# Two fused transformer layers: a second batch's chunk loaded by columns, the first phase's transfers reordered, the decayed context sum computed later

**Profile.** How to read it: one execution, slowest core, us unless ns; L and a number is a source line. 1 busy time by engine, 2 the same in 40 slices (tenths; PEclk the granted TensorE clock), 3 DMA queues, 4 the chain that set the end, 5 groups by cost and what they waited for, 6 DMA issues and landing times. The chain is left out here.

```text
span 1132.4 us, 12781 instructions
## 1 busy us (share of the span) xinstructions
PE 949.9 (84%) x4623; PEld 478.2 (42%) x4623; DVE 656.0 (58%) x1235; ACT 408.9 (36%) x716; POOL 108.1 (10%) x131
## 2 busy tenths in 40 slices
PE   4799999999947799999985877537998769999994
PEld 2334443444414455555531333224454336444443
DVE  6677656766644244355326798848899746222225
ACT  2322222222222657555434877423343331111110
POOL 2000000000020000000001002550000000233320
PEclk8899999999978899999976998768999879999997
DMA  9956886678007011200002000044000034222226
GB/s 348 378 192 233 319 311 225 234 275 342 7 1 297 1 75 65 85 1 1 1 1 68 1 1 1 0 163 210 1 1 1 1 121 180 74 94 92 87 74 232
DMA packets 39503, 135.59 MB, mean 120 GB/s; under 512 B 8545, under 2 KB 8673, under 8 KB 30482
## 3 DMA queue, kind: packets, MB, share of 16 engines
q1 hardware_dynamic: 35618, 122.72, 28.4%
q0 software_dynamic: 3680, 12.06, 3.2%
q10 hardware_dynamic: 144, 0.00, 0.0%
HBM read 124.55 MB, written 10.23 MB: 119 GB/s over the span
## 5 line engine op out<-in xcount | busy, mean ns | idle before, releaser
L504 DVE SCALAR_TENSOR_TENSOR a_acc<-a_ctx,a_wcol,a_acc 128x1024 f32<-128x1024 f32 x96 | 123.3, 1284 | 3.4
L633 ACT ACTIVATE a_ctT<-a_ring 128x512 f32<-128x512 f32 (+1 forms) x104 | 60.4, 582 | 152.9 <-PE a_ring L681 140.5
L721 PE MATMUL a_out<-a_ctx,a_a 128*64 128x512 f32 (+1 forms) x416 | 108.0, 615 | 2.7 <-DVE a_a L542 2.7
L706 PE MATMUL a_en<-a_cT,a_xnT 128*64 128x512 f32 (+1 forms) x256 | 106.8, 516 | 0.7 <-issue 0.7
L706 PE MATMUL a_en<-a_ctT,a_xnT 128*64 128x512 f32 (+1 forms) x256 | 106.9, 516 | 0.0
L2195 PE MATMUL f_a<-exp_all,exp_raw 128*128 x184 | 86.5, 594 | 1.7 <-ACT exp_raw L2111 1.7
L893 DVE TENSOR_REDUCE b_nmax<-b_sc 128x1 f32<-128x512 f32 x64 | 41.2, 685 | 66.1 <-PE b_sc L1068 66.1
L681 PEld LDWEIGHTS a_ring<-ident,a_ctx 128*128 128x128 f32 x384 | 42.4, 146 | 84.8 <-issue 44.1
L681 PE MATMUL a_ring<-ident,a_ctx 128*128 128x128 f32 x384 | 65.3, 296 | 9.2 <-DMA a_ctx<-in_ctx 8.1
L967 ACT ACTIVATE b_wts<-b_sc,b_nmax 128x512 f32<-128x512 f32 x64 | 43.6, 692 | 20.4 <-DVE b_nmax L893 20.4
L1078 PE MATMUL b_ring<-ident,b_wts 128*128 128x128 f32 x256 | 37.6, 287 | 13.7 <-ACT b_wts L967 13.6
(11 more groups left out here) (385 smaller groups left out, 1758.3 us busy)
## 6 DMA issues: line engine op xcount, KB each, us to landing
a_ctx<-in_ctx SPq DMA_DIRECT2D x48, 1024.0 KB, 7.2
a_cT<-in_ctxT SPq DMA_DIRECT2D x24, 1024.0 KB, 9.7
exp_all<-in_mr SPq DMA_DIRECT2D x8, 1536.0 KB, 16.6
b_tern_raw<-in_f SPq DMA_DIRECT2D x4, 2048.0 KB, 7.5
exp_all<-yrows SPq DMA_DIRECT2D x8, 512.0 KB, 8.1
a_ctx<-in_ctx SPq DMA_DIRECT2D x16, 130.0 KB
xrows<-exp_raw SPq DMA_DIRECT2D x8, 256.0 KB, 2.0
out<-X SPq DMA_DIRECT2D x8, 256.0 KB, 2.4
```

Of the source, the lines that this page charges most:

```text
L504: ins = nc.vector.scalar_tensor_tensor(acc[rows], src, wcol[rows, i:i + 1], acc[rows], ALU.mult, ALU.add)
L633: nc.scalar.activation(ctT[:, n % 4, 0:m], ring[n % 2][:, 0:m], ACT.Copy).then_inc(s_tc, 1)
L706: last = nc.tensor.matmul(en[h * T:(h + 1) * T, 512 * c:512 * c + cols(c)], xnT[:, k, h * T:(h + 1) * T], rhs, start=(k == 0), stop=(k == ...
L721: last = nc.tensor.matmul(out[h * T:(h + 1) * T, :], a2[0:rows, p % 2, i, h * T:(h + 1) * T], ctx[0:rows, (2 * p + h) % 4, i, :], start=(i ...
```

**Starting point.**

- time before: 1130.0 us, median of 3 runs (1128.68 to 1133.87)
- profiled execution: 1134.12 us, span 1132.4 us
- busy in the span: TensorE 949.9 us (84%), VectorE 656.0 (58%), ScalarE 408.9 (36%)
- DMA: 135.59 MB, mean 120 GB/s
- `a_ctx` transfers of 1024 KB: 48, of `a_cT` 24

**Task.**

```python
# layer 0, x1 = layernorm(x), x2 = ctx
energy = jnp.einsum('bcn,bmn->bcm', x1, x2)
attn = jax.nn.softmax(energy, axis=-1)
attn = attn / (RENORM_EPS + attn.sum(axis=1, keepdims=True))
x_r = jnp.einsum('bcm,bmn->bcn', attn, x1_2)
t = x1 - (jnp.einsum('oc,bcn->bon', conv_w, x_r) + conv_b[None, :, None])
# then batch norm, relu and x1 + ...
...
# layer 1: kv = ctx, one decayed scan over the context, of which the mean is used
K = jax.nn.sigmoid(decay)
x = jnp.einsum('btd,ed->bte', kv, W_in) + b_in
s = K * s + x_t            # for each position t
summary = jnp.mean(einsum('btd,ed->bte', states, W_out) + b_out, axis=1)
```

**Change tried.** The odd batch's chunk 1 is laid out by columns on the host (`ctxO`) and loaded as well, 1 MB a pair more, so that its four transpose steps fall away; `cT` has four buffers. Its rows are loaded as before. The transfers of the first two pairs stand in a new, explicit order, with what the energies need first; the others follow a fixed pattern, and each rows transfer waits for its own chunk of the sum. The decayed sum of pair 0 begins in pair 1, and `SUMS` tells which chunks are added during which pair, `ROWS_OUT` after which step of TensorE a finished pair's sum is gathered. The decay's columns are computed during pair 0's energies and not before them.

```diff
-    cT = sb("cT", [P, 3, KC, 512])
+    cT = sb("cT", [P, 4, KC, 512])
...
+    TS = [0, 1, 2, 3, 8, 9, 10, 11, 12]
+    NT = len(TS)
+
+    PLACE = {(0, 0): 0, (1, 0): 1, (1, 1): 2, (2, 0): 3, (3, 0): 4}
+
+    def piece(p, c, h):
+
+        return 5 * p + PLACE[c, h]
+
+    SUMS = {1: ([(0, 0)], [(0, 1)], [(0, 2)], [(0, 3)]), 2: ([(1, 0)], [(1, 1)], [(1, 2)], [(1, 3)]),
+            3: ([(2, 0)], [(2, 1)], [(2, 2)], [(2, 3)]), 4: ([(3, 0)], [(3, 1)], [(3, 2), (3, 3)], [(4, 0)]),
+            5: ([(4, 1)], [(4, 2)], [(4, 3), (5, 0)], [(5, 1)]), 6: ([(5, 2), (5, 3)], [(6, 0)], [(6, 1)], [(6, 2)]),
+            7: ([(6, 3)], [(7, 0)], [(7, 1)], [(7, 2)])}
+    ROWS_OUT = {(1, 12): 0, (2, 12): 1, (3, 12): 2, (4, 11): 3, (5, 10): 4, (6, 8): 5, (7, 6): 6}
+
     def pe_order():
 
         for j in range(LEAD):
@@ -352,15 +367,19 @@
         for p in range(NP):
             for j in range(STEPS):
                 yield ("E", p, j)
...
-                if j + LEAD < STEPS:
+                if j + LEAD in TS:
                     yield ("T", p, j + LEAD)
                 if p >= 1 and j >= 4:
                     yield ("O", p - 1, j - 4)
+                if p == 0 and j in (7, 9):
+                    yield ("W", 0, j // 9)
+                if (p, j) in ROWS_OUT:
+                    yield ("S", ROWS_OUT[p, j], 0)
             for j in range(LEAD + 1):
                 if p >= 1:
                     yield ("O", p - 1, 9 + j)
                 if j == 0:
-                    yield ("S", p, 0)
+                    yield ("X", p, 0)
                     if p + 1 < NP:
                         yield ("N", p + 1, 0)
                 elif p + 1 < NP:
@@ -368,6 +387,7 @@
             yield ("A", p, 0)
         for i in range(MT):
             yield ("O", NP - 1, i)
+        yield ("S", NP - 1, 0)
...
             def rows(b, c):
 
+                p = b // 2
+                if p >= 2:
+                    sp.wait_ge(s_o, 4 * (p - 2) + c + 1)
+                    sp.wait_ge(s_acc, 4 * (p - 2) + c + 1)
                 if c < 3:
                     main = w["ctx"][b, 0:MF * P, :].rearrange("(p i) n -> p i n", i=MF)
                     sp.dma_start(ctx[:, b % 4, 4 * c:4 * c + 4, :], main[:, 4 * c:4 * c + 4, :]).then_inc(s_ctx[b % 4][c], 16)
                 else:
                     sp.dma_start(ctx[0:ML, b % 4, MF, :], w["ctx"][b, MF * P:M, :]).then_inc(s_ctx[b % 4][3], 16)
 
-            def both(p, c):
-                if p >= 2:
-                    sp.wait_ge(s_o, 4 * (p - 2) + c + 1)
-                    sp.wait_ge(s_acc, p - 1)
-                for b in (2 * p, 2 * p + 1):
-                    rows(b, c)
-
-            def columns(p, c):
-
-                q = 4 * p + c
-                if q >= 3:
-                    sp.wait_ge(s_en, q - 2)
-                sp.dma_start(cT[:, q % 3, :, 0:cols(c)], w["ctxT"][p].rearrange("k n m -> n k m")[:, :, 512 * c:512 * c + cols(c)])\
-                    .then_inc(s_cT[q % 3], 16)
+            def columns(b, c):
+
+                p, h = b // 2, b % 2
+                q = piece(p, c, h)
+                if q >= 4:
+                    old = next(k for k, v in PLACE.items() if v == (q - 4) % 5)
+                    sp.wait_ge(s_en, 4 * ((q - 4) // 5) + old[0] + 1)
+                src = w["ctxT"][p].rearrange("k n m -> n k m")[:, :, 512 * c:512 * c + cols(c)] if h == 0 else \
+                    w["ctxO"][p].rearrange("k n m -> n k m")
+                sp.dma_start(cT[:, q % 4, :, 0:cols(c)], src).then_inc(s_cT[q % 4], 16)
 
             sp.dma_start(g.X[:, 0:FIRST, :], xv[:, 0:FIRST, :]).then_inc(s_x[0], 16)
             rows(1, 0)
             columns(0, 0)
+            columns(0, 1)
+            columns(1, 1)
+            rows(1, 2)
+            columns(0, 2)
+            rows(1, 3)
+            sp.dma_start(g.X[:, FIRST:NP, :], xv[:, FIRST:NP, :]).then_inc(s_x[1], 16)
+            columns(0, 3)
+            sp.wait_ge(s_pch, 1)
+            for h in range(2):
+                sp.dma_start(cw[h * T:(h + 1) * T, h * T:(h + 1) * T], w["conv_wT"]).then_inc(s_cw, 16)
+            for n, src in enumerate((w["conv_b"], w["bn_gamma"], w["bn_beta"])):
+                for h in range(2):
+                    sp.dma_start(vec[h * T:(h + 1) * T, n:n + 1], src.rearrange("(c o) -> c o", o=1)).then_inc(s_cw, 16)
+            rows(3, 0)
+            columns(2, 0)
             rows(0, 0)
-            sp.dma_start(g.X[:, FIRST:NP, :], xv[:, FIRST:NP, :]).then_inc(s_x[1], 16)
-            for p in range(NP):
-                if p >= 1:
-                    both(p, 0)
-                    columns(p, 0)
-                both(p, 1)
-                columns(p, 1)
-                columns(p, 2)
-                both(p, 2)
-                both(p, 3)
-                columns(p, 3)
-                if p == 0:
-                    sp.wait_ge(s_pch, 1)
-                    for h in range(2):
-                        sp.dma_start(cw[h * T:(h + 1) * T, h * T:(h + 1) * T], w["conv_wT"]).then_inc(s_cw, 16)
-                    for n, src in enumerate((w["conv_b"], w["bn_gamma"], w["bn_beta"])):
-                        for h in range(2):
-                            sp.dma_start(vec[h * T:(h + 1) * T, n:n + 1], src.rearrange("(c o) -> c o", o=1))\
-                                .then_inc(s_cw, 16)
+            columns(2, 1)
+            columns(3, 1)
+            rows(0, 1)
+            rows(1, 1)
+            rows(3, 2)
+            columns(2, 2)
+            rows(3, 3)
+            rows(0, 2)
+            rows(0, 3)
+            rows(2, 0)
+            columns(2, 3)
+            for b, c in ((3, 1), (2, 1), (2, 2), (2, 3)):
+                rows(b, c)
+            for p in range(2, NP):
+                a, b = 2 * p, 2 * p + 1
+                rows(b, 0)
+                columns(a, 0)
+                columns(a, 1)
+                rows(a, 0)
+                columns(b, 1)
+                rows(a, 1)
+                rows(b, 2)
+                columns(a, 2)
+                rows(b, 3)
+                rows(b, 1)
+                rows(a, 2)
+                rows(a, 3)
+                columns(a, 3)
...
-                for i in range(4 * c, min(4 * c + 4, MT)):
+                last = min(4 * c + 4, MT) - 1
+                for i in range(4 * c, last + 1):
                     rows = slice(0, P if i < MF else ML)
                     src = ctx[rows, s:s + 2, i, :]
                     if i == 0:
-                        ch.link(nc.vector.tensor_scalar(acc[:], src, wcol[:, 0:1], None, ALU.mult))
+                        ins = nc.vector.tensor_scalar(acc[:], src, wcol[:, 0:1], None, ALU.mult)
                     else:
                         ins = nc.vector.scalar_tensor_tensor(acc[rows], src, wcol[rows, i:i + 1], acc[rows],
                                                              ALU.mult, ALU.add)
-                        if i < MT - 1:
-                            ch.link(ins)
-                        else:
-                            ins.then_inc(s_acc, 1)
+                    if i < last:
+                        ch.link(ins)
+                    else:
+                        ins.then_inc(s_acc, 1)
+                        dve.wait_ge(s_acc, 4 * p + c + 1)
...
                     take_a2(p - 1)
                 for c in range(4):
-                    weighted_sum(p, c)
+                    if p >= 1:
+                        for pair, chunk in SUMS[p][c]:
+                            weighted_sum(pair, chunk)
                     if c < 3:
                         part_max(p, c)
+                    if p == 0 and c == 1:
+                        normal(1, range(FIRST, NP))
+                        decay_columns()
                 soft_max(p)
                 if p + FIRST < NP:
                     normalise(p + FIRST)
@@ -568,6 +621,7 @@
                     dve.wait_ge(s_xnt, p)
                     take_out(p - 1)
             take_a2(NP - 1)
+            weighted_sum(NP - 1, 3)
...
             def energies(p, j):
 
-                n = STEPS * p + j
-                pe.wait_ge(s_tc, n + 1)
+                c = j // 4
+                if j in TS:
+                    n = NT * p + TS.index(j)
+                    pe.wait_ge(s_tc, n + 1)
                 if j == 0:
                     pe.wait_ge(s_xnc, p + 1)
-                c = j // 4
-                q = 4 * p + c
                 if j % 4 == 0:
-                    pe.wait_ge(s_cT[q % 3], 16 * (q // 3 + 1))
+                    for h in range(2 if c == 1 else 1):
+                        q = piece(p, c, h)
+                        pe.wait_ge(s_cT[q % 4], 16 * (q // 4 + 1))
                 if j % 4 == 0 and p >= 1:
                     pe.wait_ge(s_a2, 5 * (p - 1) + c + 2)
                 for k in ((j % 4,) if c < 3 else range(KC)):
                     for h in range(2):
-                        if h == 0:
-                            rhs = cT[:, q % 3, k, 0:cols(c)]
+                        if h == 0 or c == 1:
```

(54 more changed lines are left out.)

**Estimate beforehand.** The first phase was taken as bound by TensorE once the second pair has begun, by transfers before. Transposes 18 plus opening 11 minus stalls 13 minus end row sum 1 gave 15 us saved: 1115 us, range 1101 to 1126.

**Outcome.** Slower: a run takes 0.8% more time than it did.

| | before | after |
|---|---|---|
| median of 16 runs | 1132.98 us (1128.68 to 1136.98) | 1141.97 us (1133.38 to 1146.13) |
| ratio | | 1.008, 95% interval 1.0059 to 1.0102 |
| profiled span | 1132.4 us | 1142.4 us |
| TensorE, VectorE busy | 949.9, 656.0 us | 940.8, 659.4 us |
| DMA | 135.59 MB | 143.97 MB |

A forecast was written before the change was run, and what follows sets the result against it.

The forecast's parts named there:

- The transposes: First phase, seven pairs after the first: four of thirteen transpose groups fewer save 2.6 us of TensorE a pair, 18 us.
- The opening: First pairs: energies wait for some 8.6 MB, not every row; 14 us gained, 3 lost again, so 11 us.
- The transfers keep up: Each pair of the first phase: DMA load rises by 1.05 MB to 11.0 MB, 320 GB/s, still under 383.
- The stalls of the late pairs: Pairs 5, 6, 7: sum running ahead and late row sums on VectorE stall about 4, 6 and 3 us, 13 us lost.
- Where the slack ends: Late pairs: slack between scaled weights and their use is 2.8 us, less 1.9 once the row sums move.
- The strongest way to slower: Late pairs' stalls halve the granted clock and heavier transfers stall every pair by 3 us: 1137 us; slower had 0.05.
- The end: End of the first phase: the row sum there adds 1 us.

**Why the prediction was wrong.**

The main cause: from pair 4 on VectorE adds the decayed sum ahead of its pair, and this brings each pair's last maximum late. ScalarE's exponentials, then its copy of the next pair's transposed x, and so TensorE wait for it. (A pair's last maximum is the one over its last context rows, without which the softmax can't begin.) Between the exponentials of pair 3 and those of pair 7 it costs 37.6 us: the changed kernel takes 173.9 us there, and 136.2 us with nothing changed but the sum put one pair behind throughout. That kernel as a whole took 1110.8 us, against 1142.0 us changed and 1133.3 us before (1133.0 in the runs beside the changed kernel). Some 26 of the 37.6 us are waits of TensorE and 9 the slower work behind them, at a lower clock; the rest is work that only stands earlier in its order.

- **The transposes: right.** Forecast were 2.6 us a pair for four of thirteen groups less, 18 us over seven pairs. The time from one pair's exponentials to the next pair's, where nothing disturbs them, fell from 36.79 to 34.06 us, 2.73 a pair, 19.1 us.
- **The opening: right.** Forecast were 11 us. Of the 18.2 us gained by pair 3's exponentials three pairs' transposes are 8.2, which leaves 10.0; at pair 0's exponentials 9.6 us were gained.
- **The transfers keep up: right.** 320 GB/s were reckoned for a pair. In the changed kernel they ran at 327 GB/s from pair 2's exponentials to pair 3's, and with the sum one pair behind at 296 GB/s over the late pairs, TensorE busy the whole time in both.
- **The stalls of the late pairs: the failed step.** The mechanism was named (a lot of four tiles, 5.25 us on VectorE, ahead of the last maximum, and VectorE idle behind late row sums), but priced at 4, 6 and 3 us in pairs 5, 6 and 7, none in pair 4, 13 us in all, for 37.6. TensorE's waits in pairs 4 to 7 were 3.7, 8.0, 10.0 and 4.1 us, 25.9 in all.
  - How late the last maximum comes: the largest part of what was missing. Measured against the start of the pair's last energies, the exponentials of pairs 4 to 7 were 3.5, 7.7, 9.8 and 4.9 us later than in an undisturbed pair. The forecast's stalls with the 0.9 us of slack that it allowed (the next point) come to at most 0.9, then 4.9, 6.9 and 3.9. It had VectorE wait for the row sums in pairs 5 and 6; it waited in all four, for 2.0, 7.0, 8.4 and 7.8 us.
  - Where the slack ends: about 1 us in each of pairs 4 to 6. It was read at the last pair, between the scaled weights and their use, 2.8 us, less 1.9 for the row sum that moves. In every other pair TensorE waits earlier for ScalarE, for the copy that stands behind the exponentials. In the kernel before, 4.28 us of VectorE work ahead of the last maximum held TensorE 2.65 us in pairs 4 to 6, a slack of 1.6 us, and 1.5 us in pair 7, the slack of 2.8. Less the same 1.9 us, nothing is left before the copy, and the changed kernel's waits there are as long as its exponentials are late; in pair 7, 4.9 us late, TensorE waits 4.1, about as the forecast's slack has it. That the lateness goes through the copy is shown by a swap: with the copy put ahead of the exponentials and the sum's schedule kept, the kernel took 1127.6 us for 1142.0.
  - The clock: it had no place in the sum. From the last energies of pair 3 to those of pair 7 TensorE was busy 147.2 us, for 136.2 us with the sum one pair behind, at a mean granted clock of 0.91 for 1.00. One row sum more, 1.9 us, lies in it; the other 9.1 us are the same work at the lower clock. TensorE stood still for 3.7 to 10.0 us, and then worked for some microseconds at the lower of its two levels, 1.2 for 2.4 GHz; behind the waits of pairs 5 and 6 two attention steps (four matmuls) took 1.98 us, where they usually take 1.08. The Trainium skill ("TensorE: Matmul & The Clock Gate", in "What's actually happening") says that the clock has only a half and a full state and falls to half when the engine has been idle; the trace agrees, with the granted clock at 0.50 from 225 to 228 and from 271 to 279 us, right behind the waits of 8.0 and 10.0 us.
- **The strongest way to slower named both a halved clock and slower transfers, 1137 us, and had 0.05.** The halved clock came true, at 9.1 us. The transfers did not: one held TensorE for 0.2 us between 53 and 312 us. That 1137 lies near the measured 1142 is in part luck: 3 us a pair for transfers stood in for stalls that were priced too low.
- **The end: right in size.** A row sum more behind the last steps was put at 1 us. It took 1.9 us, but stood where TensorE would have waited for VectorE anyway, 1.6 us for 3.1 then, so it added 0.4 us. From the last exponentials to the next phase it took 58.0 us for 57.3; this also holds a part of pair 7's wait and a lower clock in the last 20 us (0.62 for 0.83), so it doesn't measure the row sum.

The sum by what was measured: 19.1 + 10.0 - 37.6 - 0.6 = -9.1 us, the last term for 58.0 and 57.3 before rounding; the medians differ by -9.0.

What part of the 37.6 us belongs to the place of the row sums, and what to the lots: with the row sums placed earlier and all else kept, VectorE's wait for them fell from 25.2 to 6.6 us, but the stretch only from 173.9 to 168.5 us (the kernel to 1131.1 us). About 5 us come back by the placement. By lateness its share is larger: the exponentials of pairs 4 to 7 were late by 15.4 us in all for 25.9, so 10.5 us go with the row sums and 15.4 with the lots. That less came back has two reasons in that run: TensorE waited 3.1 us for sums that it now asked for too early, and the same work took 11.1 us longer at the lower clock than with the sum one pair behind, for 9.1. The lots ahead of the last maximum were not moved by themselves, so what they cost in time is not shown.

What running ahead bought is also known: the end of the phase is 5.3 us shorter than with all of the last pair's sum behind its softmax (58.0 for 63.3 us; 53.5 us with the row sums earlier, where the last 15 us ran at a clock of 0.93). It paid 37.6 us for that.

**What to carry to other kernels.**

Work put ahead of a value that another engine waits for must be priced at the first instruction that its lateness stops, found by following every engine's program order from the value on (here the copy behind the exponentials), and not at the value's own last use. Read that slack in an ordinary iteration and not in the last one, where the follow-on work is missing; and read it in the program as changed, since a step that moves elsewhere (here the row sum of 1.9 us) takes its time out of the slack. Where the stalled engine is TensorE, add to each wait of some microseconds the time of the work behind it at half clock. Here 8.0 us of waits brought 6.1 us of that, 21.8 us brought 9.1, and 15.3 us, in five shorter waits, 11.1: it doesn't go in proportion. And when busy times of two kernels are compared, let the windows begin and end at the same instructions of that engine: by the starts of the exponentials, which were late themselves, the 9.1 us look like 14.0.

**What was not expected of the hardware.**

The same is seen in the gap after the last pair, where the same code ran its last 15 to 20 us at clock 0.62 in one kernel and 0.93 in another and took 4.5 us longer; differences of that size between two kernels are not by themselves the work of an edit. And DMA from memory kept up 385 GB/s from 53 to 90 us, for 245 before, while TensorE stayed busy 36.8 of 37 us.
